# The second aggregate, r and u of a graph network leave PSUM bank by bank, with a signal for each bank

### What is the reference?

```python
def _L1_gnn_ref(x, adj, Wg0, bg0, Wg1, bg1, Wih, Whh, bih, bhh):
    h = jax.nn.relu(jnp.einsum('ts,bsh->bth', adj, x @ Wg0 + bg0))
    h = jax.nn.relu(jnp.einsum('ts,bsh->bth', adj, h @ Wg1 + bg1))
    Bv, Tv, Hd = h.shape
    for p in range(1, MAX_SKIP + 1):
        nw = Tv // p
        wins = h[:, :nw * p, :].reshape(Bv * nw, p, Hd)
        last = _lstm_last(Wih[p - 1], Whh[p - 1], bih[p - 1], bhh[p - 1], wins)
        idx = jnp.arange(nw) * p + (p - 1)
        h = h.at[:, idx, :].set(last.reshape(Bv, nw, Hd))
    return h
h = jnp.maximum(_layernorm(x, axis=-1), 0.0)
x = x + _L0_gnn_ref(h, adj, ...)
h = jnp.maximum(_layernorm(x, axis=-1), 0.0)
x = x + _L1_gnn_ref(h, adj, ...)
```

### What does the change do?

Each eviction of the aggregate (s), r and u, head and tail, is made as two instructions of one bank (128 x 512) instead of one of two banks (128 x 1024). TensorE signals r and u after each bank (`r_ps`, `u_ps` count twice as often), ScalarE and VectorE signal and wait for each bank, and TensorE waits for the bank that its next matmuls read. The aggregate itself is still signalled once for both banks (`agg2_ps`), and the last eviction, of h (`layers_head`, `layers_tail`), is as before. The order of the work on each engine is kept.

```diff
--- before.py
+++ after.py
@@ -571,35 +571,37 @@
 
             def first_weights(i, k):
 
-                pe.wait_ge(agg2_tail, 2 * i + k + 1)
                 for c in range(2):
+                    pe.wait_ge(agg2_tail, 2 * (2 * i + k) + c + 1)
                     dst = ps[:, 2 * k + c, :]
                     for n in range(2):
                         pe.matmul(dst[:, n * N:(n + 1) * N], bg_r[:, 0, :], rs_rows[:, :], start=n == 0, stop=False,
                                   skip_group_check=True)
                     cols = slice(c * BANK, (c + 1) * BANK)
-                    last = three(dst, wg_hi[:, 0, :], wg_lo[:, 0, :], s_hi[:, k, cols], s_lo[:, k, cols], False, True)
-                last.then_inc(r_ps, 1)
+                    three(dst, wg_hi[:, 0, :], wg_lo[:, 0, :], s_hi[:, k, cols], s_lo[:, k, cols],
+                          False, True).then_inc(r_ps, 1)
 
             def second_weights(i, k, rows_too):
 
-                pe.wait_ge(r_tail, 2 * i + k + 1)
                 if rows_too:
                     pe.wait_ge(x1_ready, 2 * i + 5 + k + 1)
                 else:
                     pe.wait_ge(h_tail, 2 * i + k + 1)
                 for n in range(GB * TT):
+                    if n % 4 == 0:
+                        pe.wait_ge(r_tail, 2 * (2 * i + k) + n // 4 + 1)
                     cols = slice(n // TT * N + n % TT, (n // TT + 1) * N, TT)
                     dst = ps[:, 4 + 2 * k + n // 4, (n % 4) * P:(n % 4 + 1) * P]
                     pe.matmul(dst, r_hi[:, k, cols], wg_hi[:, 1, :], start=True, stop=False, skip_group_check=True)
                     pe.matmul(dst, r_hi[:, k, cols], wg_lo[:, 1, :], start=False, stop=False, skip_group_check=True)
                     last = pe.matmul(dst, r_lo[:, k, cols], wg_hi[:, 1, :], start=False, stop=True, skip_group_check=True)
-                last.then_inc(u_ps, 1)
+                    if n % 4 == 3:
+                        last.then_inc(u_ps, 1)
 
             def second_aggregate(i, k):
 
-                pe.wait_ge(u_tail, 2 * i + k + 1)
                 for c in range(2):
+                    pe.wait_ge(u_tail, 2 * (2 * i + k) + c + 1)
                     for n in range(2):
                         pe.matmul(ps[:, 4 + 2 * k + c, n * N:(n + 1) * N], bg_r[:, 1, :], rs_rows[:, :],
                                   start=n == 0, stop=False, skip_group_check=True)
@@ -824,17 +826,20 @@
             def aggregated_head(i, k):
 
                 act.wait_ge(agg2_ps, 2 * i + k + 2)
-                act.activation(s_hi[:, k, :], both(2 * k), ACT.Copy).then_inc(agg2_head, 1)
+                for c in range(2):
+                    act.activation(s_hi[:, k, c * BANK:(c + 1) * BANK], ps[:, 2 * k + c, :], ACT.Copy).then_inc(agg2_head, 1)
 
             def first_weights_head(i, k):
 
-                act.wait_ge(r_ps, 2 * i + k + 1)
-                act.activation(r_hi[:, k, :], both(2 * k), ACT.Relu).then_inc(r_head, 1)
+                for c in range(2):
+                    act.wait_ge(r_ps, 2 * (2 * i + k) + c + 1)
+                    act.activation(r_hi[:, k, c * BANK:(c + 1) * BANK], ps[:, 2 * k + c, :], ACT.Relu).then_inc(r_head, 1)
 
             def second_weights_head(i, k):
 
-                act.wait_ge(u_ps, 2 * i + k + 1)
-                act.activation(s_hi[:, k, :], both(4 + 2 * k), ACT.Copy).then_inc(u_head, 1)
+                for c in range(2):
+                    act.wait_ge(u_ps, 2 * (2 * i + k) + c + 1)
+                    act.activation(s_hi[:, k, c * BANK:(c + 1) * BANK], ps[:, 4 + 2 * k + c, :], ACT.Copy).then_inc(u_head, 1)
 
             def layers_head(i, k):
 
@@ -1163,22 +1168,28 @@
 
             def aggregated_tail(i, k):
 
-                dve.wait_ge(agg2_head, 2 * i + k + 1)
-                dve.tensor_tensor(s_lo[:, k, :], both(2 * k), s_hi[:, k, :].bitcast(F32),
-                                  ALU.subtract).then_inc(agg2_tail, 1)
+                for c in range(2):
+                    cols = slice(c * BANK, (c + 1) * BANK)
+                    dve.wait_ge(agg2_head, 2 * (2 * i + k) + c + 1)
+                    dve.tensor_tensor(s_lo[:, k, cols], ps[:, 2 * k + c, :], s_hi[:, k, cols].bitcast(F32),
+                                      ALU.subtract).then_inc(agg2_tail, 1)
 
             def first_weights_tail(i, k):
 
-                dve.wait_ge(r_head, 2 * i + k + 1)
-                dve.scalar_tensor_tensor(out=r_lo[:, k, :], in0=both(2 * k), scalar=0.0,
-                                         in1=r_hi[:, k, :].bitcast(F32), op0=ALU.max,
-                                         op1=ALU.subtract).then_inc(r_tail, 1)
+                for c in range(2):
+                    cols = slice(c * BANK, (c + 1) * BANK)
+                    dve.wait_ge(r_head, 2 * (2 * i + k) + c + 1)
+                    dve.scalar_tensor_tensor(out=r_lo[:, k, cols], in0=ps[:, 2 * k + c, :], scalar=0.0,
+                                             in1=r_hi[:, k, cols].bitcast(F32), op0=ALU.max,
+                                             op1=ALU.subtract).then_inc(r_tail, 1)
 
             def second_weights_tail(i, k):
 
-                dve.wait_ge(u_head, 2 * i + k + 1)
-                dve.tensor_tensor(s_lo[:, k, :], both(4 + 2 * k), s_hi[:, k, :].bitcast(F32),
-                                  ALU.subtract).then_inc(u_tail, 1)
+                for c in range(2):
+                    cols = slice(c * BANK, (c + 1) * BANK)
+                    dve.wait_ge(u_head, 2 * (2 * i + k) + c + 1)
+                    dve.tensor_tensor(s_lo[:, k, cols], ps[:, 4 + 2 * k + c, :], s_hi[:, k, cols].bitcast(F32),
+                                      ALU.subtract).then_inc(u_tail, 1)
 
             def layers_tail(i, k):
```

### Where does the old version spend its time?

The page is one execution under the profiler, slowest core; times in us unless marked ns, Lnnn a source line. Parts: engine busy times, 40 slices in busy tenths (PEclk is TensorE's granted clock), DMA queues, the critical chain, the costliest instruction groups (busy, mean ns, idle before and its releaser), DMA issues.

```text
span 487.1 us, 6778 instructions
## 1 busy us (share of the span) xinstructions
PE 438.5 (90%) x2401; PEld 371.5 (76%) x2401; DVE 368.7 (76%) x704; ACT 297.8 (61%) x472; POOL 94.3 (19%) x218
## 2 busy tenths in 40 slices
PE   2589998987798999999899999999999999989983
PEld 1567874446798989898688888899998887867762
DVE  6888877888675775647999887777787958677674
ACT  1467857818654464539998876757665655554342
POOL 3999500004474728000000000000000000000000
PEclk9999998997999999999999999999999999999998
DMA  8900000000000000000000000000001010011102
GB/s 272 280 1 0 0 1 0 1 0 0 1 1 0 3 1 1 0 1 1 1 0 1 1 1 1 1 0 1 0 2 44 1 44 22 22 35 53 44 22 65
DMA packets 17291, 11.28 MB, mean 23 GB/s; under 512 B 575, under 2 KB 17134, under 8 KB 17262
## 3 DMA queue, kind: packets, MB, share of 16 engines
q1 hardware_dynamic: 17180, 10.88, 7.7%
q10 hardware_dynamic: 82, 0.02, 0.0%
HBM read 6.71 MB, written 4.19 MB: 22 GB/s over the span
## 4 chain that ended last, share of the span: by engine, by line
PE 64%; DVE 20%; ACT 7%; POOL 5%; issue 2%; DMA 1%; DVEq 0%; ACTq 0%; POOLq 0%
PE ps L427 18%; PE ps L429 17%; PE ps L428 17%; PE ps L507 5%; ACT gate L818 3%; DVE gate L1269 2%; PE ps L596 2%; PE ps L595 2%; PE ps L594 2%; POOL lnt L369 1%; DVE x_row L1316 1%; DVE gate L1343 1%; DVE gate L1349 1%; DVE h_lo L1289 1%; POOL normed L382 1%
## 5 line engine op out<-in xcount | busy, mean ns | idle before, releaser
L818 ACT ACTIVATE gate<-ps,lbias 128x512 f32<-128x512 f32 (+2 forms) x252 | 147.7, 657 | 79.9 <-PE ps L429 73.8
L427 PE MATMUL ps<-h_hi,wl_hi 128*128 128x512 f32 (+2 forms) x252 | 94.9, 377 | 5.2 <-DVE x_row L1316 3.9
L428 PE MATMUL ps<-h_lo,wl_hi 128*128 128x512 f32 (+2 forms) x252 | 93.1, 369 | 0.0
L429 PE MATMUL ps<-h_hi,wl_lo 128*128 128x512 f32 (+2 forms) x252 | 92.9, 369 | 0.0
L1343 DVE TENSOR_TENSOR gate<-gate 128x512 f32<-128x512 f32 (+2 forms) x36 | 22.0, 612 | 50.5 <-ACT gate L818 50.5
L427 PEld LDWEIGHTS ps<-h_hi,wl_hi 128*128 128x128 f32 x252 | 47.6, 189 | 15.5 <-issue 6.0
L427 PE MATMUL ps<-mid_hi,wl_hi 128*128 128x512 f32 (+2 forms) x144 | 52.0, 361 | 1.6 <-DVE mid_lo L1289 1.6
L429 PEld LDWEIGHTS ps<-h_hi,wl_lo 128*128 128x128 f32 x252 | 47.6, 189 | 7.0
L428 PEld LDWEIGHTS ps<-h_lo,wl_hi 128*128 128x128 f32 x252 | 47.6, 189 | 5.9
L428 PE MATMUL ps<-mid_lo,wl_hi 128*128 128x512 f32 (+2 forms) x144 | 51.6, 358 | 0.0
L429 PE MATMUL ps<-mid_hi,wl_lo 128*128 128x512 f32 (+2 forms) x144 | 51.5, 358 | 0.0
(11 more groups left out here) (179 smaller groups left out, 951.4 us busy)
## 6 DMA issues: line engine op xcount, KB each, us to landing
out_dram<-x_row SPq DMA_DIRECT2D x16, 256.0 KB, 2.3
x_row<-in_x_dram SPq DMA_DIRECT2D x3, 1024.0 KB, 11.2
x_row<-in_x_dram SPq DMA_DIRECT2D x2, 512.0 KB, 5.1
raw_l<-in_L_gnn_Wih_dram SPq DMA_DIRECT2D x4, 256.0 KB, 6.2
raw_l<-in_L_gnn_Whh_dram SPq DMA_DIRECT2D x3, 256.0 KB, 5.0
raw_a<-in_adj_dram SPq DMA_DIRECT2D x1, 256.0 KB, 2.7
raw<-in_L_gnn_W_dram SPq DMA_DIRECT2D x2, 128.0 KB, 7.3
raw_g<-in_L_gnn_Wg_dram SPq DMA_DIRECT2D x2, 64.0 KB, 6.3
```

The lines of the kernel that those rows point to most:

```text
L427: pe.matmul(dst, w_hi, m_hi, start=start, stop=False, skip_group_check=True)
L428: pe.matmul(dst, w_hi, m_lo, start=False, stop=False, skip_group_check=True)
L429: return pe.matmul(dst, w_lo, m_hi, start=False, stop=stop, skip_group_check=True)
L818: act.activation(gate[:, u % SLOTS, f, 0:cols], ps[:, bank_of(u, f), 0:cols], ACT.Tanh if f == 2 else ACT.Sigmoid, bias=lbias[:, col:col + ...
```

### What were the times without the change?

| | |
|---|---|
| median of 3 runs | 487.41 us (487.39 to 489.08) |
| profiled execution | 488.97 us, span 487.1 us |
| granted TensorE clock, mean | 0.985 of full speed |
| busy: TensorE (PE) | 438.5 us, 90% of the span |
| busy: VectorE (DVE) | 368.7 us, 76% |
| busy: ScalarE (ACT) | 297.8 us, 61% |
| busy: GpSimd (POOL) | 94.3 us, 19% |
| chain that ended last | PE 64%, DVE 20%, ACT 7%, POOL 5%, issue 2% |

### Did it help?

About level: a run takes 0.44% less time than it did.

The kernel after takes 486.15 us (median of 16 runs, 485.71 to 487.79). Against the kernel before, run beside it on the same chip (median 489.03 us of 16 runs), the ratio is 0.9956, 95% interval 0.994 to 0.9973: faster by 0.44%, between 0.27 and 0.6%. Runs of either kernel fall into groups some 1.6 us apart, so a median depends on how many runs fall into which: the two medians are 2.9 us apart, the lowest runs (487.32 and 485.71 us) 1.6, and the three runs of before that were known first had a median of 487.41 us. The profiled executions have spans of 487.1 and 485.9 us.

A forecast was written before the change was run, and what follows sets the result against it. The prediction took TensorE to bound the graph layers (about 128 to 219 us). Closing its gap at s twice gains 1.0 us, ScalarE and VectorE cost 0, the recurrent stage is unchanged: 487.4 - 1.0 = 486.4 us, between 485.3 and 488.2.

The forecast's parts named there:

- The place: First row of group 1's first weights, where TensorE waits for s: two waits, 1.0 us together, 0.5 us at most.
- The gap: TensorE idle 0.52 us until 181.44, waiting for s; it occurs twice, so closing it is worth 1.0 us at most.
- TensorE didn't wait for it: All the rest of r and u becomes ready earlier, but TensorE did not wait for it; no gain counted.
- How the gap closed: VectorE, on row statistics until 180.06, takes bank 0 until 180.7, bank 1 until 181.3; TensorE needs bank 0 at 180.92.
- ScalarE's price: Splitting costs ScalarE 0.28 us for each of 24 evictions, about 7 us where it has idle time; counted as 0.
- The prediction's way to a slower kernel: Each of 24 further TensorE waits breaks its stream by 0.11 us, 2.6 us in all: 489.0 us; slower by over 0.5%: 5%.

### Why was the prediction right in time and direction, and what it had wrong?

**The place was right, and the time was met partly by luck.** The forecast was 487.4 - 1.0 = 486.4 us (485.3 to 488.2), by closing a gap of TensorE that occurs twice, in chunks 2 and 3, where the first weights of group 1 wait for s. The kernel takes 486.15 us, and this gap is gone from the waits. But the graph layers became 1.81 us shorter, not 1.0, and the 487.4 us at the start of the sum was the median of three runs, where 16 runs of the same kernel have 489.03 us. The first error made the forecast too high and the second made it too low.

**The main cause of the gain** is that s and r leave PSUM by bank together: in chunks 2 and 3 TensorE then goes from the first weights of both groups to the second weights without a break, and starts the second weights 0.79 and 0.80 us earlier. With 0.24 us in chunk 1 this is, within 0.02, the 1.81 us by which the stage is shorter (62.71 to 60.90 us).

**The gap was taken too small.** The prediction said "so the change is worth 1.0 us at most", twice the 0.52 us of idle time shown. The two closings are worth 1.59 us. In chunk 2 of the kernel before, the last matmul ahead of the gap starts at 180.53 and the one behind it at 181.44. The idle time of a row is counted from the modelled end of the matmul before it, here 0.39 us after its start, at 180.92; but in a stream the next matmul starts about 0.23 us after such a one, so TensorE could have gone on at 180.76, and it lost 0.68 us. The first pair behind the wait then cost another 0.10 us (0.34 us to the next row, where a pair in the stream takes 0.24). The sum, 0.78 us, is what the run after shows within 0.02. The Trainium skill says of the record, in "Perfetto Trace Analysis", section "Tensor Engine Instruction (MATMUL, LD_WEIGHTS)", that the end time of a matmul is computed from the instruction, not observed; the trace fits that, with 0.40 us shown for rows that follow each other after 0.24 us.

**"TensorE didn't wait for it" was true of r in the kernel before, and not of a kernel without the gap.** The prediction credited s alone and said that r merely becomes ready earlier. With only s by bank the stage was 0.21 us shorter: in chunks 2 and 3 TensorE came to r 0.8 us sooner and waited 0.52 us idle for it, once in each, and those chunks gained nothing. With only r by bank the stage was 0.25 us shorter, and the gap at s stayed. Both small gains are the same small delay in chunk 1, which either split removes. With both, and u left in one piece, it was 1.81 us shorter. The wait for s was the first of two that stood nearly in line; the wait for r right behind it has to go with it. The sum came out because the change had both; the reason given for it would have failed for s alone.

**How the gap closed was half told.** The prediction has VectorE held by the row statistics until 180.06, and TensorE going on as soon as bank 0 is ready. The whole change with TensorE waiting for both banks shortened the stage by 0.97 us, so that about half of the gain is the overlap of ScalarE and VectorE and 0.84 us is TensorE's wait by bank. The overlap begins one eviction earlier than the prediction has it: VectorE starts on group 0's s at 176.66 us instead of 177.28, and so is through the same row statistics at 179.50 instead of 180.06 (TensorE is only 0.19 us earlier there). What this earlier start is worth by itself was not tried.

```profile
177.87 1.63 DVE L955 BATCH_NORM_STATS2 lnst<-x_row 128x6 f32<-128x128 f32 x8
```

**Chunk 0 was left out, and rightly cost nothing.** The window of the waits began at 128 us, and so missed the largest wait for s, 2.4 us at 126 us. The change takes 1.0 us off it, and TensorE loses it again at the next wait, for rows that ScalarE and GpSimd make in their own time (their tail starts at 128.00 before and 128.03 after).

**Chunk 1's 0.24 us was not foreseen.** There r came so little too late that the kernel before shows no idle time, only a first matmul that reads r 0.13 us late and 0.33 us long, where 0.22 is usual.

**ScalarE's price was less than feared.** The prediction took 0.28 us for each eviction, about 7 us in all, from a row with a bias and other functions, and counted it as 0 because ScalarE has idle time there. ScalarE's busy time grew by 2.8 us. The two halves of s take 0.60 us each but overlap: 1.09 us from the first start to the last end, where one instruction took 1.03; those of r stand apart, each behind its own bank. VectorE's pair takes 1.29 us against 1.23. The prediction's way to a slower kernel (489.0 us), a break of 0.11 us at each of TensorE's 24 further waits, did not come: a matmul pair behind a wait that is already met takes 0.40 us as the others do.

**u was split for nothing.** With u left in one piece the stage took the same 60.90 us.

**The end gave a part back in the profiled execution.** At the start of the recurrent stage it is 1.76 us ahead, at the end of the span 1.2 us; the last section says where the rest went.

### What carries over to other kernels?

When a wait is to be removed, look at what the engine meets next and how late that will be once it arrives earlier: here two waits in line had to go together, and in the chunks where they stood, the split of either alone was worth nothing. To split an eviction by bank cost 0.06 us on either evicting engine here where the two instructions followed each other closely, and it paid twice: the evicting engines overlapped, and TensorE could start on the first bank. To size a stall of TensorE, take the distance from start to start against that of an undisturbed stretch, not the idle time shown.

### What did the runs show of the hardware that was not expected?

The second product of the first network (56 matmuls of f32, at 77 us, which no kernel here changes) took 25.83 us in the profiled execution of before, 25.86 in that of after, and 24.31 us in the one with s alone by bank, as the chains of waits give it:

```profile
77.33 25.83 PE ps L507 x56
```
```profile
77.28 24.31 PE ps L507 x56
```

The granted clock of TensorE from 77 to 82 us was 0.66 of full speed in the first and 1.00 in the last, full speed after that in both. In the first it was 0.50, the lower of the two levels (1.2 GHz against 2.4), from 77 to 80 us. What TensorE did ahead was alike: a clock of 1.00 until 77 us, and 2.4 us of idle time in front of this product. Only profiled executions show this; five of the six have the lower clock here, with a product of 25.8 to 26.0 us.

The lower level shows again at the end of the program. The last eight transposes before the output took 1.19 us in the profile of before and 1.94 in that of after, each behind 2.9 us in which TensorE stood idle:

```profile
482.12 1.19 PE L678 MATMUL ps<-ident,sum_odd 128*128 128x128 f32 x8 [2.89 <-DVE sum_odd L1266]
```
```profile
480.42 1.94 PE L680 MATMUL ps<-ident,sum_odd 128*128 128x128 f32 x8 [2.88 <-DVE sum_odd L1277]
```

The granted clock was 1.00 from 480 to 483 us before, and 0.50 after. The later transposes hold up the last rows: from their start to the end of the span it takes 5.0 us before and 5.5 after, which is most of the 0.56 us by which the lead shrank from 1.76 to 1.2 us. Whether this comes with the change is open. The same eight took 1.19 us with s alone and with r alone by bank, 1.86 us with s and r, and 1.94 us with the whole change and TensorE waiting for both banks: the three profiles with both s and r by bank have the lower level, the three without have not. With one profile of each kernel, no run shows why.
